# Graph attention in two score passes, with the second pass's keys on the partitions

**Trace summary.** How to read it: one execution, slowest core, us unless ns; L and a number is a source line. 1 busy time by engine, 2 the same in 40 slices (tenths; PEclk the granted TensorE clock), 3 DMA queues, 4 the chain that set the end, 5 groups by cost and what they waited for, 6 DMA issues and landing times.

```text
span 3137.0 us, 83137 instructions
## 1 busy us (share of the span) xinstructions
PE 3063.6 (98%) x30272; PEld 2230.7 (71%) x30272; DVE 2093.9 (67%) x3781; ACT 2122.6 (68%) x3716; POOL 51.4 (2%) x132
## 2 busy tenths in 40 slices
PE   6999999999999999999999999999989999999999
PEld 4777767777677776777667776677766777767775
DVE  5667756677467774677656776567765677756675
ACT  4777756777467774677647776577765677757784
POOL 0000000000000000000000000000000000000000
PEclk8999999999999999999999999999999999999999
DMA  7322432224322243222432234322343223432221
GB/s 240 114 74 75 114 113 80 74 68 125 96 80 70 70 134 88 80 66 74 137 85 80 65 81 130 89 75 67 89 118 94 70 70 90 124 87 64 63 62 41
DMA packets 235499, 283.41 MB, mean 90 GB/s; under 512 B 38544, under 2 KB 133904, under 8 KB 234288
## 3 DMA queue, kind: packets, MB, share of 16 engines
q1 hardware_dynamic: 235056, 277.63, 31.9%
HBM read 120.19 MB, written 23.07 MB: 46 GB/s over the span
## 4 chain that ended last, share of the span: by engine, by line
PE 91%; issue 3%; SPq 2%; DVE 2%; DMA 1%; ACT 1%; DVEq 0%; ACTq 0%; POOL 0%; POOLq 0%
PE blockT L495 27%; PE scores L530 20%; PE o_acc L505 17%; PE side L465 16%; PE side L481 6%; SPq L332 2%; PE side L476 1%; PE scores L481 1%; PE side L469 1%; DVE probsT L819 1%; DMA xbuf<-in_x 1%; PE side L448 1%; ACT part_hi L597 0%; PE scores L465 0%; SPq L322 0%
## 5 line engine op out<-in xcount | busy, mean ns | idle before, releaser
L810 DVE CUSTOM_DVE_ANT_0 scores<-scores,adj_sb 128x1024 f32<-128x1024 f32 x1024 | 1260.6, 1231 | 743.8 <-PE scores L530 740.8
L650 ACT ACTIVATE probs<-scores,neg_max 128x1024 f32<-128x1024 f32 x1024 | 1141.7, 1115 | 270.8 <-DVE neg_max L810 220.1
L495 PE MATMUL blockT<-ident,probs 128*128 128x128 f32 x8192 | 1159.8, 274 | 8.0 <-DVE probsT L819 4.2
L619 ACT ACTIVATE probsT<-blockT 128x512 f32<-128x512 f32 x1280 | 753.9, 597 | 607.6 <-PE blockT L495 602.6
L495 PEld LDWEIGHTS blockT<-ident,probs 128*128 128x128 f32 x8192 | 985.9, 141 | 235.6 <-issue 32.2
L530 PE MATMUL scores<-k_stack,q_stack 128*128 128x512 f32 x2048 | 752.6, 449 | 34.7 <-issue 28.4
L505 PE MATMUL o_acc<-probsT,v_sb 128*32 128x128 f32 x16384 | 660.1, 279 | 0.4 <-ACT oT L625 0.4
L465 PE MATMUL side<-hT_hi,w_part 128*128 128x512 f32 x1488 | 622.8, 432 | 2.6 <-DMA w_part<-wv_split 2.6
L819 DVE COPY probsT<-blockT 128x512 f32<-128x512 f32 x768 | 526.5, 686 | 88.1 <-PE blockT L495 81.6
L505 PEld LDWEIGHTS o_acc<-probsT,v_sb 128*32 128x32 f32 x16384 | 385.3, 109 | 264.1 <-issue 207.2
L530 PEld LDWEIGHTS scores<-k_stack,q_stack 128*128 128x128 f32 x2048 | 306.6, 189 | 239.3 <-issue 218.7
(11 more groups left out here) (62 smaller groups left out, 812.6 us busy)
## 6 DMA issues: line engine op xcount, KB each, us to landing
xbuf<-in_x SPq DMA_DIRECT2D x128, 256.0 KB, 3.2
adj_sb<-in_adj SPq DMA_DIRECT2D x64, 512.0 KB, 4.2
k_stack<-part_hi SPq DMA_DIRECT2D x504, 64.0 KB, 2.0
k_stack<-part_lo SPq DMA_DIRECT2D x504, 64.0 KB, 2.0
q_stack<-part_hi SPq DMA_DIRECT2D x504, 64.0 KB, 2.0
q_stack<-part_lo SPq DMA_DIRECT2D x504, 64.0 KB, 2.0
out<-xbuf SPq DMA_DIRECT2D x64, 256.0 KB, 2.1
w_part<-wk_split SPq DMA_DIRECT2D x31, 512.0 KB, 4.4
```

Source lines behind the costliest of these rows:

```text
L495: last = nc.tensor.transpose(blockT[:, mi % 2, j * P:(j + 1) * P], probs[:, t % 2, j, mi * P:(mi + 1) * P], ident[:, :])
L619: nc.scalar.activation(probsT[:, mi % 4, :], blockT[:, mi % 2, :], ACT.Copy).then_inc(act_brought, 1)
L650: nc.scalar.activation(probs[:, t % 2, j, :], scores[:, s % 2, :], ACT.Exp, bias=neg_max[:, g % 2, t * J + j:t * J + j + 1], scale=-1.0, a ...
L810: nc.vector.tensor_tensor_reduce(out=scores[:, s % 2, :], in0=scores[:, s % 2, :], in1=adj_sb[:, t, :], scale=-2.0, scalar=BIG, op0=ALU.ad ...
```

**Old kernel.**

- Time, median of 3 runs: 3135.37 us (3135.21 to 3136.39)
- Span of the profiled execution: 3137.0 us
- TensorE (PE) busy: 3063.6 us, 98%
- VectorE (DVE) busy: 2093.9 us, 67%
- ScalarE (ACT) busy: 2122.6 us, 68%
- GpSimd (POOL) busy: 51.4 us, 2%
- Mean share of DMA queue 1: 31.9% of 16 engines

**Computes.**

```python
# x (8, 1024, 512), adj (8, 1024, 1024), four (512, 512) weights, 16 heads of 32
h = jnp.maximum(_layernorm(x, axis=-1), 0.0)
q, k, v = (split_heads(h @ W.T) for W in (Wq, Wk, Wv))
a = jnp.einsum('bhnd,bhmd->bhnm', q, k) * 512 ** (-0.5) + (adj + adj)[:, None]
row_nonzero = jnp.any(a != 0, axis=-1, keepdims=True)
p = jax.nn.softmax(jnp.where(row_nonzero, a, -jnp.inf), axis=-1)
p = jnp.where(jnp.isnan(p), 0.0, p)
o = jnp.einsum('bhnm,bhmd->bhnd', p, v).transpose(0, 2, 1, 3).reshape(B, N, D)
out = x + o @ Wo.T
```

**Change tried.** Scores are made twice. A phase is now 4 heads and 512 queries; 8 phases of 16 slots make a batch. In `scores_rows` the queries lie on the partitions, as before, and only the row maxima are kept. They are transposed, negated, split into a high and a low part, joined by a flag for rows whose maximum is zero, sent through DRAM and placed as three more rows under the stacked queries; the keys have rows of ones there. In `scores_t`, a phase later, the keys lie on the partitions, and the product, now of depth 99, gives the score less the row's maximum. VectorE adds the transposed adjacency (a second copy, given by the host), ScalarE takes the exponential, and the result feeds the products with v as it is, over 512 queries at once. The row sums are made by adding the probability tiles on GpSimd and then a product with ones on TensorE; the inverse goes through two more small units. v is projected straight into its final layout, so it is no longer transposed. Normalisation of x moves to GpSimd.

```diff
+PH = 2 * G
+SL = 16
+SLOTS = PH * SL
+LAG = 6
+PV_LAG = 5
+TAIL = 33
+FLAG_ROWS = 3
+STACK = 96
+DEPTH = STACK + FLAG_ROWS
+O_AT = (21, 24, 30, 37, 40, 46, 53, 54)
...
+    for ph in range(PH):
+        s = ph * SL
+        put(0, (s + 1,), ("m", (ph - 1) % PH), -1 if ph == 0 else 0)
+        put(0, (s + 11,), ("sum", (ph - 2) % PH), -1 if ph < 2 else 0)
+        put(0, (s + 12,), ("sT", (ph - 2) % PH), -1 if ph < 2 else 0)
+        put(0, (s + 15,), ("rB", (ph - 2) % PH), -1 if ph < 2 else 0)
+        early, late = (s + 2, s + 2, s + 4, s + 4), (s + 9, s + 9, s + 10, s + 10)
+        if ph % 2 == 0:
+            put(0, early, ("q", ph + 1), 0)
+            put(0, late, ("q", (ph + 2) % PH), 1 if ph + 2 == PH else 0)
         else:
+            g = (ph + 1) // 2
+            put(0, early, ("k", g % G, 0), 1 if g == G else 0)
+            put(0, late, ("k", g % G, 1), 1 if g == G else 0)
+    for p, base, off in ((0, 0, 0), (1, 64, 0)):
+        put(1, (base + 5, base + 5, base + 6, base + 6), ("v", p, 1), off)
+        put(1, (base + 8,) * 4, ("v", p, 2), off)
+        put(1, (base + 13, base + 13, base + 14, base + 14), ("v", p, 3), off)
+    put(1, (62,) * 4, ("v", 1, 0), 0)
+    put(1, (126,) * 4, ("v", 0, 0), 1)
+    for t in range(T):
+        put(1, (O_AT[t],) * 4, ("o", t), -1)
+        put(1, (HT_AT[t],), ("hT", t), 1)
...
+        probs = sb("probs", [P, 4, J, HN])
+        acc = sb("acc", [P, J, HN])
...
+        s1 = psum("s1", [P, N])
+        s2 = psum("s2", [P, 2, 2, HN])
+        o_acc = psum("o_acc", [P, HN])
+        side = psum("side", [P, HN])
...
+                            sp.dma_start(m_dram[hh % 2].rearrange("f s n -> s f n"),
+                                         m_rows[:, :, :].bitcast(F32)).then_inc(m_stored, 16)
+                            wait_apart(sp, m_stored, (bb * PH + hh + 1) * 16)
+                            sp.dma_start(q_st[STACK:DEPTH, hh % 4, :, :].bitcast(F32),
+                                         m_dram[hh % 2].rearrange("f (j t) n -> f j (t n)", j=J)
+                                         ).then_inc(m_placed[hh % 4], 16)
...
-            def transposes(tile, t, mi):
-                if mi == 0:
-                    wait(pe, exp_done, tile * J + J)
-                if mi >= 2:
-                    brought(pe, tile, mi - 2)
-                else:
-                    brought(pe, tile - 1, mi + 6)
-                for j in range(J):
-                    last = nc.tensor.transpose(blockT[:, mi % 2, j * P:(j + 1) * P],
-                                               probs[:, t % 2, j, mi * P:(mi + 1) * P], ident[:, :])
-                last.then_inc(block_done, 1)
...
+            def scores_t(b, i2):
+                h, u = i2 // SL, i2 % SL
+                if u == 0:
+                    wait(pe, m_placed[h % 4], (b * 2 + h // 4 + 1) * 16)
+                    if isinstance(b, int) and b == 0 and h == 0:
+                        wait(pe, shift_set, 2)
+                wait(pe, exp_done, b * SLOTS + i2 - 1)
+                for e in range(2):
+                    j = u % 2 * 2 + e
+                    mm = nc.tensor.matmul(s2[:, u % 2, e, :], k_st[0:DEPTH, h // 2 % 2, j, u // 2 * P:(u // 2 + 1) * P],
+                                          q_st[0:DEPTH, h % 4, j, :], start=True, stop=True)
+                mm.then_inc(s2_done, 1)
+            def scores_rows(b, s):
+                h, tl, j = s // SL, s % SL // J, s % J
+                g = h // 2
+                if s % SL == 0:
+                    for c in range(2):
+                        wait(pe, k_stacked[g % 2][c], (b * 2 + g // 2 + 1) * 16 * 12)
+                    wait(pe, q_stacked[h % 4], (b * 2 + h // 4 + 1) * 16 * 12)
+                wait(pe, max_done, b * SLOTS + s)
+                for c in range(2):
+                    mm = nc.tensor.matmul(s1[:, c * HN:(c + 1) * HN], q_st[0:STACK, h % 4, j, tl * P:(tl + 1) * P],
+                                          k_st[0:STACK, g % 2, j, c * HN:(c + 1) * HN], start=True, stop=True)
+                mm.then_inc(s1_done, 1)
+            def products(b, first, last, h, i):
+                pair = h // 4
+                if h % 4 == 0:
+                    if pair == 0 and i == 0:
+                        v_at = (HEAD.index(("v", 0, 0)) if isinstance(b, int) and b == 0
+                                else index_before(b, first, ("v", 0, 0), 1))
+                    else:
+                        v_at = index(b, first, last, ("v", pair, i), 0)
+                    wait(pe, side_retired, v_at + 1)
+                if i == 0:
+                    wait(pe, o_brought, b * PH + h)
+                for mi in (2 * i, 2 * i + 1):
+                    wait(pe, exp_done, b * SLOTS + h * SL + 2 * mi + 2)
+                    for j in range(J):
+                        at = h // 2 % 2 * P + j * HD
+                        mm = nc.tensor.matmul(o_acc[j * HD:(j + 1) * HD, :], v_sb[:, pair, mi, at:at + HD],
+                                              probs[:, mi % 4, j, :], start=mi == 0, stop=mi == 7,
+                                              tile_position=(0, j * HD))
+                    mm.then_inc(pv_done, 1)
...
+                    place = in_pass(b, first, s - SL - LAG - PV_LAG, SLOTS)
+                    if place and place[1] % 4 == 0:
+                        products(place[0], first, last, place[1] // SL, place[1] % SL // 4)
+                    for _, u, off, p, e in now:
+                        if u[0] in ("sum", "rB"):
+                            side_part(b + off, u, p, e, index(b, first, last, u, off))
...
+                    place = in_pass(b, first, s - SL - LAG, SLOTS)
+                    if place:
+                        scores_t(*place)
+                    if s < SLOTS:
+                        scores_rows(b, s)
+                    for _, u, off, p, e in now:
+                        if u[0] not in ("sum", "rB"):
+                            side_part(b + off, u, p, e, index(b, first, last, u, off))
...
-            def bring(tile, mi):
-                act.wait_ge(block_done, tile * 8 + mi + 1)
-                wait(act, pv_done, tile * 8 + mi - 3)
-                nc.scalar.activation(probsT[:, mi % 4, :], blockT[:, mi % 2, :], ACT.Copy).then_inc(act_brought, 1)
...
+            def exponent(b, i2):
+                h, u = i2 // SL, i2 % SL
+                mi, pair = u // 2, u % 2
+                act.wait_ge(biased, b * SLOTS + i2 + 1)
+                if pair == 0 and not (isinstance(b, int) and b == 0 and h == 0 and mi < 4):
+                    wait(act, pv_done, b * 8 * PH + h * T + mi - 3)
+                    before = (h, mi - 4) if mi >= 4 else (h - 1, mi + 4)
+                    wait(act, acc_done, (b * PH + before[0]) * 7 + max(before[1], 1))
+                nc.scalar.activation(probs[:, mi % 4, 2 * pair:2 * pair + 2, :], s2[:, pair, :, :], ACT.Exp, scale=2.0
+                                     ).then_inc(exp_done, 1)
...
+            def row_step(b, s):
+                n = s // J
+                h = s // SL
+                wait_apart(dve, s1_done, b * SLOTS + s + 1)
+                if s % J == 0:
+                    wait_apart(dve, row_loaded[n % 2], (b * 16 + n // 2 + 1) * 16)
+                at = s % J * 4 + n % 4
+                nc.vector.tensor_tensor_reduce(out=s1[:, :], in0=s1[:, :], in1=adj_row[:, n % 2, :], scale=1.0,
+                                               scalar=-BIG, op0=ALU.add, op1=ALU.max,
+                                               accum_out=row_max[:, h % 2, at:at + 1]).then_inc(max_done, 1)
+            def add_bias(b, i2):
+                h, u = i2 // SL, i2 % SL
+                n = h * T + u // 2
+                dve.wait_ge(s2_done, b * SLOTS + i2 + 1)
+                if u % 2 == 0:
+                    wait(dve, col_loaded[n % 4], (b * 16 + n // 4 + 1) * 16)
+                copies = adj_col[:, n % 4, :].unsqueeze(1).to_broadcast([P, 2, HN])
+                nc.vector.tensor_tensor(s2[:, u % 2, :, :], s2[:, u % 2, :, :], copies, ALU.add).then_inc(biased, 1)
...
+            def gather(b, h, mi, summed):
+                pool.wait_ge(exp_done, b * SLOTS + h * SL + 2 * mi + 2)
+                if mi == 1:
+                    if not (isinstance(b, int) and b == 0 and h == 0):
+                        pool.wait_ge(side_computed, summed + 1)
+                    nc.gpsimd.tensor_tensor(acc[:, :, :], probs[:, 0], probs[:, 1], ALU.add).then_inc(acc_done, 1)
+                else:
+                    pool.wait_ge(acc_done, (b * PH + h) * 7 + mi - 1)
+                    nc.gpsimd.tensor_tensor(acc[:, :, :], acc[:, :, :], probs[:, mi % 4], ALU.add).then_inc(acc_done, 1)
```

More of the change, by code:

```diff
@@ L24 @@
 BIG = 3.0e38
[L34 to L37, removed]
-def plan():
[L49 to L68, removed]
-        else:
[L70 to L76, removed]
@@ new lines, with put @@
+HT_AT = (85, 86, 88, 93, 102, 104, 109, 110)
+O_END = (144, 145, 146, 147, 156, 157, 158, 159)
+def plan():
+    rows = []
```

(183 more changed lines are left out.)

940 lines of the change are left out of this document (435 added, 505 removed).

**Estimate beforehand.** VectorE was taken as the new bound, idling while TensorE works through bundled slots: some 3,280 us for 64 phases, 250 for v and o units, 70 for head and tail; predicted 3,580 us, range 3,180 to 3,840.

**Outcome.** New time over old: 1.268, so slower.

The changed kernel takes 3978.97 us (median of 4 runs, 3966.69 to 3981.1), against 3135.29 for the kernel before on the same chip: a ratio of 1.268 (95% interval 1.266 to 1.270), 844 us slower. The direction was as forecast; the time lies outside the range of 3,180 to 3,840.

What follows compares the result with a forecast made beforehand.

Steps and rivals of the forecast that it cites:

- the removed transposes and copies do not pay: Transposes leave TensorE, 768 copies (526.5 us) leave VectorE, yet the kernel gets slower by over 0.2%: chance 0.85.
- bundles stall VectorE through the single buffer: Row scores wait in s1 for VectorE's previous maximum; TensorE work between them beyond VectorE's 2.7 us leaves VectorE idle.
- The sizes of the three bundled slots: Per phase of 16 slots, three slots with projection parts and bundled products take 4.0, 4.3 and 5.2 us.
- All slots together: Per phase eight slots at 2.7 us, three bundled, five at about 3.3: some 51 us, 3,280 for 64 phases.
- the v and o units: These units run 2 us over in each of 16 slots of a batch, adding some 250 us.
- Head and tail: The kernel's start and end, outside the phases, add 70 us.
- TensorE "off its bound": TensorE sheds two sets per step, gains one product pair and needs some 2,500 us in all, no longer the bound.
- VectorE's slot of 2.7 us: Per step, the bias-and-maximum pass with its read plus a bias addition of about 1.23: 2.6 us, with gaps about 2.7.
- The way to a faster kernel: Bundles hide behind VectorE: 1024 steps at 2.65 plus 230 and 70, about 3,015 us; chance of faster 0.13.

**Why the direction was right and the size wrong.**

The main cause of the slowdown is that TensorE and VectorE work in turns through one row-score buffer, and that TensorE's waits in these turns go with half its clock for much of what it does next. The changed kernel took 3979 us against 3135: VectorE waited 842.9 us for second-pass scores and TensorE 655.7 us for row maxima, and TensorE's mean granted clock was 0.818. Kept busy with 2,256 useless matmuls in the slots where it would wait, it ran at 0.983 and the kernel took 3645 us; with the second-pass scores also issued ahead of TensorE's bulk work, 3537 us. With VectorE's row maximum cut to 8 of 1024 columns on top of that, 3308 us. Clock and order are thus shown for 442 of the 844 us, and the row pass for some 210 to 230 more. Of the 170 us left, 140 went when half of the useless matmuls were taken out again; the rest is not resolved. That the single buffer is what ties the two engines follows from the program and the waits; a kernel with two was not run.

In what follows a phase is four heads on 512 queries, in 16 slots. A slot makes one row product and one second-pass product on TensorE and two passes on VectorE. A bundled slot also has projection parts and products with v, which TensorE makes ahead of the next second-pass scores.

- **That the removed transposes and copies do not pay:** right. The transposes were 27% of the chain of waits before, and their absence shows as idle time, TensorE busy 80% instead of 98%: VectorE, 2% of that chain before, is 24% of it now.
- **That bundles stall VectorE through the single buffer:** right as a mechanism. In one slot with two projection parts and two tiles of products, VectorE waited 4.6 of 7.1 us. Moving the second-pass scores ahead of the bundles, with nothing else changed, took 220 us. It cut this wait from 843 us to 18, but the wait for row scores rose from 98 to 637, so that VectorE's waits for scores fell from 941 to 655 us in sum.
- **The sizes of the three bundled slots, 4.0, 4.3 and 5.2 us, 13.5 in sum:** this step failed. They were added up from matmul spacings of the kernel before, whose clock was nearly full throughout, and carried to a kernel in which TensorE waits. Nor do they follow from the terms given with them: two score pairs (1.1), two projection parts (1.45) and two tiles of products (1.8 to 2.3) add up to 4.4 to 4.9 us, where the forecast said 4.2 to 5.2. The three longest slots of a phase measured 6.4, 6.2 and 5.6 us, 18.2 in sum (medians from one bias addition to the next, over 64 phases). With the clock held at 0.983 they were 4.4, 5.7 and 5.6, or 15.7: the clock makes up about half of the excess. The one of 6.4 and 4.4 holds just the terms named. The slot of 5.6 us is the same at either clock, as there TensorE's row-sum product waits for ScalarE and VectorE to empty the one side bank (0.59 and 0.69 us), and the next scores come behind it; the forecast of the bundles had no such term.
- **All slots together:** forecast 55.2 us a phase (3,280 us over 64, and 250 for the v and o units), measured 59.6 on average, and 54.4 with the clock held. With the clock held the kernel took 3645 us, inside the range: 334 of the 399 us that the forecast was short went with the clock. That it then came so close is partly luck, as the other errors offset each other.
- **Head and tail, 70 us:** too small. 132 us pass before the first bias addition and some 34 behind the last slot, in the changed kernel as with the useless matmuls. The terms of the forecast also add up to 3,600 us and not to 3,580.
- **TensorE "off its bound" at some 2,500 us:** too low. The forecast's own terms, two sets of transposes off and one product pair on, give 2.59 us a step or 2,650 us. With the clock held, TensorE was busy 3184 us including 2,256 added matmuls; at 0.235 us each these are 530, so its own work is an estimated 2,650 us. At the clock that it got it was busy 3189 us, more than in the kernel before.
- **VectorE's slot of 2.7 us:** too long. Where nothing stalls it, a slot takes 2.28 us (median), because an instruction starts before the one ahead has ended: in one such slot the addition starts 0.08 us before the row maximum's end, beside its read. This error was in the other direction and hid part of the first.
- **The way to a faster kernel, VectorE at its own pace:** did not happen. VectorE was busy only 69%.

The granted clock of this kernel goes between 0.50 and 1.00. Around one bundled slot it was 1.00 over 3 us in which TensorE was busy 2.67 us, 0.89 over the next 3 us, with TensorE busy 1.20 us, then 0.50 for 9 us, and it came back to 0.90 late in the bundle. The Trainium skill, page "TensorE: Matmul & The Clock Gate", section "What's actually happening", says that the clock passed to the array depends on how busy it has been, with only a half and a full rate; the trace agrees, by these windows. The Trainium skill, page "TensorE: Matmul & The Clock Gate", section "A second HAM failure mode: psum-queue depth-cycling", tells of a kernel in which short idle spells of TensorE between groups of matmuls are enough to make its clock go up and down; the trace agrees, with 552 waits for row maxima, none over 2.6 us, beside a mean granted clock of 0.818.

GpSimd was no part of it. An add of 128 x 2048 took 4.56 us, seven of them 32 us of a phase of 62 (3979 over 64); with the adds cut to 8 of each 512 columns the kernel took 3996 us. The Trainium skill, page "GPSIMD Engine Reference", section "Elementwise — side-by-side cycle accounting", has 4497 ns for a `tensor_tensor` add of 2048 fp32 elements; the trace agrees, with 4558.

**What to carry to other kernels.**

Before matmul spacings of a kernel that keeps TensorE full are used for one that does not, ask where TensorE will wait: here the clock was at half for much of the bulk work behind the waits, and useless matmuls in the gaps gave back 334 us. Where two engines take turns on one buffer, add up the work between two turns slot by slot and not by the mean, with the passes of other engines that must empty a shared bank in between: both engines had room on average (80% and 69% busy) and the kernel was 27% slower. Spreading work by a plan helps only if the new places are empty: with the products with v issued in halves, twice as often, the kernel gained only 47 us of 844, as the halves fell on slots that already held other work.

**What was not expected of the hardware.**

- The mean granted clock was 0.818 though none of TensorE's 552 waits for row maxima was over 2.6 us; at 0.50 the projection matmuls of 512 columns start 0.42 us apart, at 1.00 0.235.
- More work made the kernel faster: 2,256 added matmuls, 334 us less.
- Two VectorE passes on PSUM of 1.24 and 1.23 us, with a read of 0.14 us, repeat every 2.28 us where nothing stalls them, less than the 2.61 us of their durations.
